# Masks behind their pair's products, transposes that write the token order, and a new order for the last gathers

## The diff under test

It has three parts. First, in a scores piece the mask products of strips 0 and 1 and their "pair full" signal are issued directly behind the products of strips 0 and 1, ahead of the wait for the second pair and its products. Second, the transposes of `turn` and `merge` write their columns into PSUM in the order that the reader wants (stride 4 elements, and stride 64 elements), and ScalarE's copies out of PSUM become plain ones. Third, for job 15 the last two gathers stand ahead of job 14's power of the variance in GpSimd's order, VectorE adds job 14's scaled rows after job 15's combining instead of before it, and job 15's variance and its power use the buffers and semaphores of MID in place of END.

```diff
-    "gather2": (..., (22.521, 23.93)),
-    "gather3": (..., (22.899, 26.09)),
+    "gather2": (..., (22.521, 23.1)),
+    "gather3": (..., (22.899, 23.2)),
-    "end_add": (..., (24.406, 24.351)),
+    "end_add": (..., (25.3, 24.351)),
...
 def turn(m):                                             # PE
-    mm = pe.transpose(bank(("turn", m))[:, tt * P:(tt + 1) * P], xn[:, m % 4, tt, :], ident[:, :])
+    of_seq = bank(("turn", m))[:, tt // 2 * S:tt // 2 * S + S]
+    mm = pe.transpose(of_seq.rearrange("p (n h g) -> p h g n", h=2, g=2)[:, tt % 2, :, :],
+                      xn[:, m % 4, tt, :], ident[:, :])
...
 def scores(n, i):                                        # PE
     for a in range(2):
         if no:
             pe.wait_ge(pair_free[a], no)
         for j in (2 * a, 2 * a + 1):
             ...                                          # late block, L665
         for j in (2 * a, 2 * a + 1):
             ...                                          # early block, L671
-    for a in range(2):
         for j in (2 * a, 2 * a + 1):
             ...                                          # mask, L679
         mm.then_inc(pair_full[a], 1)
...
 def merge(m):                                            # PE
-    mm = pe.transpose(bank(use)[:, tt * P:(tt + 1) * P], attn[:, tt, :], ident[:, :])
+    of_seq = bank(use)[:, tt // 2 * S:tt // 2 * S + S].rearrange("p (r n) -> p n r", r=RATE)
+    mm = pe.transpose(of_seq[:, P // RATE * (tt % 2):P // RATE * (tt % 2) + P // RATE, :], attn[:, tt, :],
+                      ident[:, :])
...
 def turn(m):                                             # ACT
-    sc.activation(xn_t[:, :].rearrange("p (q n r) -> p q r n", q=2, r=RATE),
-                  bank(("turn", m)).rearrange("p (q r n) -> p q r n", q=2, r=RATE), ACT.Copy)
+    sc.activation(xn_t[:, :], bank(("turn", m)), ACT.Copy)
...
 def merge(m):                                            # ACT
-    sc.activation(attn_feat[:, :].rearrange("p (q r n) -> p q n r", q=2, r=RATE),
-                  bank(("merge", m)).rearrange("p (q n r) -> p q n r", q=2, r=RATE), ACT.Copy)
+    sc.activation(attn_feat[:, :], bank(("merge", m)), ACT.Copy)
...
 def combine_last():                                      # DVE, job 15
-    dve.tensor_scalar(var_eps[:, END, :], ...).then_inc(var_ready[END], 1)
+    dve.tensor_scalar(var_eps[:, MID, :], ...).then_inc(var_ready[MID], 1)
...
 def finish_last():                                       # DVE, job 15
-    dve.wait_ge(rstd_ready[END], m + 1)
+    dve.wait_ge(rstd_ready[MID], JOBS + 1)               # and rstd[:, MID, ...] below
...
 def end_norm(m):                                         # POOL
+    if m == JOBS - 1:
+        return powers(MID, JOBS)
     powers(END, m)
```

More of the change, by code:

```diff
@@ L146 @@
     "end_norm_apply": ((24.692, 25.03), (24.834, 24.887), (24.861, 25.083), (28.65, 27.9), (24.401, 23.402)),
-    "end_add": ((24.966, 25.798), (24.991, 25.316), (24.987, 25.537), (29.05, 28.521), (24.406, 24.351)),
+    "end_add": ((24.966, 25.798), (24.991, 25.316), (24.987, 25.537), (29.05, 28.521), (25.3, 24.351)),
     "store": ((), (), (26.312, 26.019), (33.935, 34.683), (29.55, 31.262)),
@@ L869, in turn @@
                 full(sc, ("turn", m))
-                sc.activation(xn_t[:, :].rearrange("p (q n r) -> p q r n", q=2, r=RATE),
-                              bank(("turn", m)).rearrange("p (q r n) -> p q r n", q=2, r=RATE), ACT.Copy
-                              ).then_inc(free_sem(("turn", m)), 1)
+                sc.activation(xn_t[:, :], bank(("turn", m)), ACT.Copy).then_inc(free_sem(("turn", m)), 1)
             def project(m, which):
@@ L903, in merge @@
                 full(sc, ("merge", m))
-                sc.activation(attn_feat[:, :].rearrange("p (q r n) -> p q n r", q=2, r=RATE),
-                              bank(("merge", m)).rearrange("p (q n r) -> p q n r", q=2, r=RATE), ACT.Copy
-                              ).then_inc(free_sem(("merge", m)), 1)
+                sc.activation(attn_feat[:, :], bank(("merge", m)), ACT.Copy).then_inc(free_sem(("merge", m)), 1)
             def gate(m):
@@ L1296, in combine_last @@
                                                  op0=ALU.subtract, op1=ALU.mult)
-                dve.tensor_scalar(var_eps[:, END, :], moments[:, END, :, 1], EPS, None, ALU.add
-                                  ).then_inc(var_ready[END], 1)
+                dve.tensor_scalar(var_eps[:, MID, :], moments[:, END, :, 1], EPS, None, ALU.add
+                                  ).then_inc(var_ready[MID], 1)
                 step(dve.scalar_tensor_tensor(out=first[:, TT - 1, :], in0=first[:, TT - 1, :],
@@ L1325, in finish_last @@
                 settle()
-                dve.wait_ge(rstd_ready[END], m + 1)
+                dve.wait_ge(rstd_ready[MID], JOBS + 1)
                 for tt in range(TT):
                     out_rows = chunk_rows(m)[:, tt, :]
-                    ins = dve.scalar_tensor_tensor(out=out_rows, in0=rows[:, tt, :], scalar=rstd[:, END, tt:tt + 1],
+                    ins = dve.scalar_tensor_tensor(out=out_rows, in0=rows[:, tt, :], scalar=rstd[:, MID, tt:tt + 1],
                                                    in1=out_rows, op0=ALU.mult, op1=ALU.add)
```

## The computation

```python
x = x + 0.5 * ffn(layernorm(x))
x = x + longnet(layernorm(x))     # 4 phases (position mod 4), softmax over 64 tokens each, / 4
x = x + 0.5 * ffn(layernorm(x))

def ffn(x):                        # b 16, s 256, d 128; 16 heads of 8; 8 experts, top 2, width 512
    q, k, v = split(x @ w_qkv)
    scores = where(causal, q @ k.T / sqrt(8), min)
    h = layernorm(x + (softmax(scores) @ v) @ w_o, g1, b1)
    topv, topi = top_k(softmax(h @ wg), 2)
    w = topv / topv.sum()
    y = gelu(h @ w1[e] + bb1[e]) @ w2[e] + bb2[e]     # for every expert e
    return layernorm(h + sum_e w[e] * y[e], g2, b2)
```

## Baseline

| what | value |
|---|---|
| median of 3 runs | 1022.84 us (1018.44 to 1025.4) |
| profiled execution, its own time | 1021.26 us |
| span of the profiled execution | 1019.5 us |
| PE busy | 919.8 us (90%) |
| DVE busy | 693.1 us (68%) |
| ACT busy | 661.6 us (65%) |
| POOL busy | 572.3 us (56%) |
| PE busy from 200 to 400 us | 197.81 us |
| PE busy from 400 to 600 us | 198.50 us |
| PE busy from 600 to 840 us | 237.44 us |
| PE busy from 985 us to the end | 0 us |
| mask products (L679) | 512, mean 193 ns, 35.9 us busy |
| transposes of `turn` (L629) and `merge` (L737) | 64 each, median 273 ns each |
| wait of DVE for the mask products before its maxima (L1058) | 106.8 us |

### Its profile

The page is one execution under the profiler, slowest core; times in us unless marked ns, Lnnn a source line. Parts: engine busy times, 40 slices in busy tenths (PEclk is TensorE's granted clock), DMA queues, the critical chain, the costliest instruction groups (busy, mean ns, idle before and its releaser), DMA issues.

```text
span 1019.5 us, 29762 instructions
## 1 busy us (share of the span) xinstructions
PE 919.8 (90%) x10918; PEld 754.7 (74%) x10918; DVE 693.1 (68%) x2483; ACT 661.6 (65%) x1494; POOL 572.3 (56%) x693
## 2 busy tenths in 40 slices
PE   3799997999999999999999999999999999887850
PEld 2566674788887888878888888888888887876840
DVE  6665676757668976888578967898578754830245
ACT  1244443587887787877878787887778788553520
POOL 3133447624777556764677556844785478751444
PEclk9778798999999999999999999999999999997885
DMA  2498114465666565766566566756676765799731
GB/s 72 101 182 211 32 43 141 129 171 177 207 185 198 165 207 159 239 195 172 171 185 173 207 198 172 204 163 207 181 231 173 221 200 182 271 327 311 264 88 46
DMA packets 120199, 182.51 MB, mean 179 GB/s; under 512 B 13144, under 2 KB 83192, under 8 KB 120056
## 3 DMA queue, kind: packets, MB, share of 16 engines
q1 hardware_dynamic: 111864, 163.83, 54.7%
q0 software_dynamic: 8192, 16.79, 5.5%
HBM read 145.10 MB, written 40.19 MB: 182 GB/s over the span
## 4 chain that ended last, share of the span: by engine, by line
PE 72%; DVE 14%; issue 3%; DMA 3%; POOL 3%; ACT 3%; SPq 1%; POOLq 0%; DVEq 0%; ACTq 0%
PE ps_ring L807 13%; PE ps_ring L816 12%; PE ps_quad L665 7%; PE ps_quad L698 6%; PE ps_quad L694 6%; PE ps_ring L711 6%; PE ps_ring L726 3%; PE ps_ring L638 3%; PE ps_quad L671 2%; PE ps_ring L715 2%; PE ps_ring L798 2%; DVE picked L1346 2%; POOL picked L1513 2%; DMA tile_rows<-sorted_rows 2%; DVE shift_cols L1058 2%
## 5 line engine op out<-in xcount | busy, mean ns | idle before, releaser
L890 ACT ACTIVATE probs<-ps_quad 128x768 f32<-128x768 f32 x256 | 193.1, 805 | 105.0 <-PE ps_quad L698 104.8
L1444 POOL TENSOR_SCALAR_AFFINE_SELECT probs<-probs 128x512 f32<-128x512 f32 x256 | 168.9, 675 | 156.8 <-ACT probs L890 153.4
L1058 DVE TENSOR_REDUCE shift_cols<-ps_quad 128x2 f32<-128x512 f32 (+3 forms) x256 | 149.9, 586 | 110.6 <-PE ps_quad L679 106.8
L928 ACT ACTIVATE act<-ps_ring,weights 128x128 f32<-128x128 f32 x696 | 189.2, 388 | 31.7 <-PE ps_ring L807 31.1
L816 PE MATMUL ps_ring<-weights,act 128*128 128x128 f32 x1392 | 181.3, 280 | 8.6 <-ACT act L928 5.9
L807 PE MATMUL ps_ring<-tile_t,weights 128*128 128x128 f32 x1392 | 183.9, 282 | 1.6 <-DVE tile_y L1270 0.9
L807 PEld LDWEIGHTS ps_ring<-tile_t,weights 128*128 128x128 f32 x1392 | 167.6, 194 | 17.1 <-issue 14.7
L816 PEld LDWEIGHTS ps_ring<-weights,act 128*128 128x128 f32 x1392 | 165.9, 193 | 17.3 <-ACT act L928 7.8
L1513 POOL DMA_INDIRECT picked<-sorted_outputs,place x128 | 126.1, 985 | 74.7 <-issue 37.0
L1495 POOL DMA_INDIRECT sorted_rows<-h_rows,place x128 | 131.1, 1024 | 53.3 <-issue 32.5
L1449 POOL TENSOR_TENSOR rstd<-var_eps,power 128x4 f32<-128x4 f32 x56 | 58.8, 1050 | 109.3 <-DVE var_eps L997 105.6
(11 more groups left out here) (202 smaller groups left out, 1490.0 us busy)
## 6 DMA issues: line engine op xcount, KB each, us to landing
weights<-expert_weights SPq DMA_DIRECT2D x174, 578.0 KB, 5.0
tile_rows<-sorted_rows SPq DMA_DIRECT2D x56, 192.0 KB, 3.6
sorted_outputs<-tile_y SPq DMA_DIRECT2D x56, 192.0 KB
query_key_parts<-qk SPq DMA_DIRECT2D x32, 256.0 KB, 4.6
sorted_rows<-zeros SPq DMA_DIRECT2D x3, 1472.0 KB, 11.8
k<-query_key_parts SPq DMA_DIRECT2D x64, 64.0 KB
q<-query_key_parts SPq DMA_DIRECT2D x64, 64.0 KB
xs<-in_L_attn_x SPq DMA_DIRECT2D x32, 64.0 KB, 2.3
```

What stands on the lines that cost most here:

```text
L890: sc.activation(probs[:, r % PROBS, 2 * a:2 * a + 2, :], ps_quad[:, 2 * a:2 * a + 2, 0:3 * P], ACT.Exp, scale=HD ** -0.5).then_inc(pair_fr ...
L928: ins = sc.activation(act[:, k % ACTS, f, :], bank(use)[:, f * P:(f + 1) * P], ACT.Gelu_apprx_tanh, bias=weights_of(k)[:, 2 * F + f:2 * F ...
L1058: dve.tensor_reduce(shift_cols[:, late, groups], ps_quad[:, groups, 0:split], AX.X, ALU.max)
L1444: pool.affine_select(out=both, in_=both, compare_op=ALU.is_ge, fill=0.0, base=0, pattern=[[0, 2], [0, 2], [1, P]], channel_multiplier=-1). ...
```

## On the chip

Change in run time: +0.4%.

The changed kernel took 1026.43 us (median of 42 runs, 1019.08 to 1032.46); the kernel before took 1022.16 us in runs beside it (median of 42, 1016.74 to 1028.57). The ratio is 1.004, with a 95% interval of 1.0026 to 1.0055: slower by some 4 us. The forecast was about 3 us faster, 1020 us.

What follows compares the result with a forecast made beforehand. The prediction took TensorE to bound the middle of the kernel, busy 198.5 of 200 us. Its terms, -2 (masks) -0.5 -1 (copies) +0.7 (end), summed to about -3 us, giving 1020 us, with a range of 1011 to 1028 us.

Steps and rivals of the forecast that it cites:

- the masks' new place: Scores pieces: VectorE's first-pair maxima start earlier, cutting TensorE's 9.0 us of waits for them; counted as 2 us won.
- The slower outcome that the forecast named: Scores pieces: second pair's products queue behind first pair's masks, 0.1 us in 128 pieces, 13 us, 1033 us; slower-by-over-1% chance 0.08.
- The copies and transposes: `turn` and `merge`: contiguous copies 0.5 us shorter each, winning 0.5 us at the start, 1 us inside; strided transposes no slower.
- ScalarE's 14 us: ScalarE's two copies per job: 0.5 us less each, 32 times, 16 us of ScalarE, mostly not counted since it has idle time.
- The end: Kernel's end: last gather 1.5 us earlier, but job 14's late addition crowds the stores; 0.7 us lost, not 1.5 won.
- eight store calls in a row: Kernel's end: job 14's four store calls stand before job 15's; eight from 1010.2 end at 1015.3, against 1014.62 before.
- the one that took the last store call for what sets the end: Kernel's end: the last store call moving from 1014.62 to 1015.3 was counted as 0.7 us lost.

## Afterwards

### Why the prediction went the wrong way

**The main cause of the outcome is the masks' new place, and it acts on TensorE's issue, not on its work.** With this part alone, put into the kernel before, the kernel took 1030.81 us, ratio 1.0092 (1.0056 to 1.0127); with all else of the change and the masks left where they were it took 1019.36 us, ratio 0.997 (0.995 to 0.9989). In the scores pieces strips 2 and 3 of the array started 0.25 to 0.33 us into the piece, where they had started at 0.03 us whenever their banks were free, and the next piece started 0.14 to 0.31 us later (medians by size). Between two fixed pieces, at full granted clock, the whole change made 493.3 us into 499.5 us: 13.7 us more in scores pieces, 4.9 us less in exps pieces, which had waited for VectorE before, and 2.5 us less in all else.

**How it comes about.** Strips run side by side only when TensorE's instruction stream has reached them. Before, four passes for strip 0 and four for strip 1 (a late and an early product, two passes each) stood ahead of the second pair, and strip 2 started 27 ns after strip 0. With the mask there is a fifth in each of the two strips, and strip 2 started 12 or 13 ns after strip 0 had begun its second pass, in all four sizes of the late block (253, 279, 306 and 333 ns against 240, 267, 293 and 320). With the mask moved one step further, behind the second pair's late products, strip 2 started at 27 ns again, pieces of three of the four sizes took exactly as long as before, and the kernel took 1013.83 us, ratio 0.9907 (0.9871 to 0.9943); how much of that is owed to the order stays open, since most of its lead over the kernel with the masks put back arises before the clock is granted in full. That the stream can run four passes ahead on a strip and not five fits every one of these numbers, but no run varied the count by itself, nor the kind of the fifth (bf16 behind f32). Nor did a run test the rival that the limit is on waiting passes of all strips together. The traces lean against it, by a few ns: before, strip 3 started at 33 ns with seven earlier passes not yet started; in the changed kernel seven were left when strip 0 began its second pass, yet strip 2 started only after strip 1 had begun its own, with six left. So the depth is argued and the hold-up is shown.

**Step that failed: the masks' new place was counted as a gain of 2 us with nothing against it.** The forecast said that the mask products are neither fewer nor smaller and that their new place starts VectorE's maxima earlier, "some tenths of a microsecond in each of 128 pieces", which shortens TensorE's waits for them. It put the effect on TensorE's own stream at nothing. Measured, this part alone cost about 9 us. The gain was of the forecast's order: with the masks one step later, where TensorE is not held up, the waits for maxima were 6.6 us against 7.8 us with the masks at their old place. But the signal did not rise tenths of a microsecond earlier. The mask that carries the first pair's signal starts at the same moment as before (604, 630, 657 and 682 ns into the piece), since the masks wait for their own strip's products in either order, and the shortest time to VectorE's first maximum fell by only 0.06 us. In the changed kernel the waits for maxima fell further, from 9.0 to 4.3 us; most of that must be TensorE coming to them later, which is no gain. The forecast took the place in the program as the place in time; on four strips these are different.

**The slower outcome that the forecast named came nearest.** It was that the second pair's products queue behind the first pair's masks, which wait for their own products to drain, at 0.1 us in 128 pieces, 13 us. The second pair did queue behind them, but not until the masks could start: strip 2 started at 253 to 333 ns, the first mask at 597 to 676 ns. A piece was longer by 226, 253, 137 and 307 ns at the median, on average over twice the 0.1 us, and in the exps pieces about a third of it came back: with an expert piece behind it, the median exps piece took 1166 ns before and 881 ns after. What was misjudged is the chance, 0.08 for slower by over 1%, and the price missing from the sum. In the timeline of one piece before, the eight late passes of all four strips begin and end within 0.62 us, though the two passes of one strip alone start 0.27 us apart: the four strips started together, while four passes each of strips 0 and 1 stand ahead of strip 2 in the program. That was a sign that the stream ran ahead over several passes of a strip, and that this was a thing to lose. The measured 1026.43 us lies inside the forecast's range of 1011 to 1028 us, but by the width of the range and not by its working.

**The copies and transposes: right.** The forecast was 0.5 us less per copy, 0.5 us won at the start, 1 us inside, and strided transposes no slower. The copies went from 1115 and 1104 ns to 609 and 622 ns. TensorE's wait for the first copy went from 2.6 to 2.1 us. The median time from a transposing piece's first product to the next piece's stayed at 530 ns (`turn`), and was 464 before and 450 ns after (`merge`); the masks' move alone, without strided transposes, gave 450 ns too, and the strided transposes without that move 463 ns, so the stride did not change it. ScalarE's 14 us (16 in the forecast) came to little where TensorE bounds, as forecast: between the two fixed pieces, without the masks' move, it took 492.5 us against 493.3, 0.8 us less in one trace against one.

**The end: 1.4 us won, not 0.7 us lost.** The forecast had the last gather 1.5 us earlier (measured 1.4 us against the last product), the statistics too, and eight store calls in a row (last call 31.8 us behind the last product before, 32.5 us after: 0.8 us, 0.7 us in the forecast). The failed step is the one that took the last store call for what sets the end. GpSimd's closing drain took 9.0 us in every profile and began with its last power, so the end follows that power: 36.7 us from the last product to the end before, 35.2 us after. With the two gathers put back and the stores left crowded it was 36.7 us again, though the last store call came at 34.0 us instead of 31.8 us. The 4.9 us between the last store call and the end of the span, in the trace before, were there to be asked about.

**The sum.** Forecast: -2 (masks) -0.5 -1 (copies) +0.7 (end) = -3 us. Measured: about +9 (masks alone) and -3 (the rest, with -1.4 at the end, -0.5 at the start and -0.8 between the two fixed pieces in the traces) = +6 us, and the whole kernel +4 us; the intervals of these are about 1.5 to 3.7 us wide to each side, so the two agree.

### What to carry to other kernels

When products run side by side on row strips, what counted here is how much each strip is given before the stream turns to the next one; hand every strip its first product early, and put an addition to a strip (here a mask) behind the first products of the others. A signal moved ahead in the program comes earlier only as far as the work on its own strip lets it: read that from the start of the signalling instruction, which here did not move (the signal was worth 0.06 us). And look at which engine's closing comes last before shortening a kernel's end; here the last GpSimd instruction mattered and the last store did not.

### What the runs showed of the hardware that was not expected

- On row strips, products start out of program order: with four passes in each of strips 0 and 1 ahead of them, the first products of strips 2 and 3 started 27 and 33 ns after strip 0's first, while the early products of strip 0, which stand ahead in the program, started at 376 ns (late blocks of 160 columns). The Trainium skill, TensorE: Matmul & The Clock Gate, The mechanism, has matmuls strictly in order in start and end; the starts in the traces here differ across strips, and the measurement decides. The ends are modelled by the profile and say nothing on it.
- One more pass per strip (five instead of four) held the next strips back until strips 0 and 1 had begun their second pass, 0.25 to 0.33 us.
- GpSimd's closing drain took 9.01 to 9.04 us in all six profiles, from the start of its last power, while SyncE's took 7 ns. Why it takes so long, no run shows.
- Writing a transpose's columns into PSUM at a stride of 4 or 64 elements cost nothing that shows: with the masks at their old place the pieces took 530 and 463 ns against 530 and 464 ns, with the masks moved 530 and 450 ns with and without the stride.
- ScalarE copied 128x512 f32 out of PSUM in 609 ns with contiguous columns and in 1115 ns with reordered ones.
